# Row maxima of an attention layer, stacked in two halves of the heads

### What does this kernel compute?

```python
q = (x @ Wq).reshape(b, n, 2 * H, D).transpose(0, 2, 1, 3) * D ** (-0.5)   # H = 8, D = 8
k = (x @ Wk).reshape(b, n, 2 * H, D).transpose(0, 2, 1, 3)
v = (x @ Wv).reshape(b, n, H, 2 * D).transpose(0, 2, 1, 3)
scores = jnp.einsum('bhqd,bhkd->bhqk', q, k)
attn = jax.nn.softmax(scores, axis=-1).reshape(b, H, 2, n, n)
lam = jnp.exp(jnp.sum(lq1 * lk1)) - jnp.exp(jnp.sum(lq2 * lk2)) + lam_init
w_diff = attn[:, :, 0] - lam * attn[:, :, 1]
o = jnp.einsum('bhqk,bhkd->bhqd', w_diff, v)
```

### What does the change do?

VectorE splits the maxima before they are turned, as 128 x 32 values for each half of the heads, in four operations, after row maxima 32 (block 7) and 64 (block 13). TensorE turns the three bf16 parts of a half together, by a matmul with a bf16 identity. ScalarE copies each turned half (24 x 512) out of PSUM. Each half has three DMAs of its own into q_stack. Transposed score 0 waits for the first half, transposed score 32 for the second.

```diff
--- before.py
+++ after.py
@@ -1281,8 +1281,12 @@
     RP = 8
     pt = sb("probs_T", [P, RP, T])
     mx = sb("row_max", [P, TJ, SH])
-    nm = sb("minus_max", [SH, T])
-    nmp = sb("minus_max_parts", [SH, PARTS, T], BF16)
+
+    HH = SH // 2
+    mr = sb("max_rest", [P, TJ, HH])
+    mp = sb("max_parts", [P, 2, TJ, PARTS, HH], BF16)
+    nmp = sb("minus_max_parts", [PARTS * HH, 2, T], BF16)
+    ident_b = sb("ident_b", [P, P], BF16)
     ot = sb("out_T", [P, T])
     rc = sb("out_recip", [P, TJ, GH])
     t0 = sb("out_0", [P, TJ, 2, VD])
@@ -1309,7 +1313,7 @@
     set_vec = sem("l1_set_vec")
     set_act = sem("l1_set_act")
     set_pe = sem("l1_set_pe")
-    SET_VEC = 9
+    SET_VEC = 10
     def hold(eng):
 
         eng.sem_inc(passed, 1)
@@ -1334,9 +1338,10 @@
 
     s_ready = signal("tensor", "s_ready", AT, lead=LEAD + 2)
     maxed = signal("vector", "maxed", AT, lead=LEAD + 2)
-    m_turned = signal("tensor", "m_turned")
-    m_done = signal("vector", "m_done", 5)
-    m_stacked = signal("sync", "m_stacked", 16 * PARTS)
+    m_split = signal("vector", "m_split", 8)
+    m_turned = signal("tensor", "m_turned", 2)
+    m_copied = signal("scalar", "m_copied", 2)
+    m_stacked = [signal("sync", f"m_stacked{e}", 16 * PARTS) for e in range(2)]
 
     st_ready = signal("tensor", "st_ready", AT)
     exped = signal("scalar", "exped", AT)
@@ -1416,14 +1421,14 @@
                              q_in[k:k + 1, :, heads, :].broadcast_to([PARTS, HD, GH, T]))\
                     .then_inc(stacked[g].sem, 16)
 
-        def stack_max(s, b):
+        def stack_max(s, b, e):
             sp.wait_ge(pv_done.sem, pv_done.at(s - 2))
+            hold(sp)
+            sp.wait_ge(m_copied.sem, m_copied.at(s, e + 1))
+            hold(sp)
             for k in range(PARTS):
-                hold(sp)
-                sp.wait_ge(m_done.sem, m_done.at(s, (2, 4, 5)[k]))
-                hold(sp)
-                sp.dma_start(qs[KR + k:KR + k + 1, b, :, :], nmp[:, k, :]).then_inc(m_stacked.sem, 16)
-
+                sp.dma_start(qs[KR + k:KR + k + 1, b, HH * e:HH * (e + 1), :], nmp[HH * k:HH * (k + 1), e, :])\
+                    .then_inc(m_stacked[e].sem, 16)
 
         sp.wait_ge(set_vec, SET_VEC)
         hold(sp)
@@ -1436,14 +1441,16 @@
         save(1, 1)
         for g in range(HG):
             load(1, 1, g)
-        stack_max(0, 0)
+        for e in range(2):
+            stack_max(0, 0, e)
         with sp.Fori(0, NB // 2) as m:
             for b in range(2):
                 s = 2 * m + b
+                stack_max(s + 1, 1 - b, 0)
                 save(s + 2, b)
                 for g in range(HG - 1):
                     load(s + 2, b, g)
-                stack_max(s + 1, 1 - b)
+                stack_max(s + 1, 1 - b, 1)
                 load(s + 2, b, HG - 1)
         if out is not None:
             for s in range(NB):
@@ -1454,7 +1461,8 @@
         sp.wait_ge(qk_saved.sem, qk_saved.at(NB + 1))
         for g in range(HG):
             sp.wait_ge(stacked[g].sem, stacked[g].at(NB + 1))
-        sp.wait_ge(m_stacked.sem, m_stacked.at(NB))
+        for e in range(2):
+            sp.wait_ge(m_stacked[e].sem, m_stacked[e].at(NB))
 
     @block.tensor
     def _(pe):
@@ -1483,7 +1491,7 @@
 
         def project_v(s, b):
 
-            pe.wait_ge(m_done.sem, m_done.at(s, 1))
+            pe.wait_ge(m_copied.sem, m_copied.at(s))
             for j in range(TJ):
                 last = nc.tensor.matmul(p_m[:, j * P:(j + 1) * P], xT[:, b, j * P:(j + 1) * P], W("wv"),
                                         start=True, stop=True)
@@ -1497,20 +1505,25 @@
             nc.tensor.matmul(p_s[i % 3][:, :], qs[0:KR, b, h, j * P:(j + 1) * P], ks[0:KR, b, h, :],
                              start=True, stop=True).then_inc(s_ready.sem, 1)
 
-        def turn_max(s):
-
-            pe.wait_ge(maxed.sem, maxed.at(s))
-            pe.wait_ge(qk_read.sem, qk_read.at(s + 1))
-            pe.wait_ge(ao_read.sem, ao_read.at(s - 2))
+        def turn_max(s, e):
+            pe.wait_ge(m_split.sem, m_split.at(s, 4 * (e + 1)))
+            if e == 0:
+                pe.wait_ge(qk_read.sem, qk_read.at(s + 1))
+            else:
+                pe.wait_ge(m_copied.sem, m_copied.at(s, e))
+                pe.wait_ge(ao_read.sem, ao_read.at(s - 2))
             for j in range(TJ):
-                last = nc.tensor.transpose(p_m[0:SH, j * P:(j + 1) * P], mx[:, j, :], ident)
+                last = nc.tensor.matmul(p_m[0:PARTS * HH, j * P:(j + 1) * P],
+                                        mp[:, e, j, :, :].rearrange("p k h -> p (k h)"), ident_b[:, :],
+                                        start=True, stop=True)
             last.then_inc(m_turned.sem, 1)
 
         def score_T(s, b, i):
 
             g, j, h = place(i)
-            if i == 0:
-                pe.wait_ge(m_stacked.sem, m_stacked.at(s))
+            if i % (AT // 2) == 0:
+                half = m_stacked[i // (AT // 2)]
+                pe.wait_ge(half.sem, half.at(s))
             pe.wait_ge(exped.sem, exped.at(s, i - 1))
             nc.tensor.matmul(p_st[i % 2][:, :], ks[:, b, h, j * P:(j + 1) * P], qs[:, b, h, :],
                              start=True, stop=True).then_inc(st_ready.sem, 1)
@@ -1538,7 +1551,7 @@
         def turn_heads(s, last_step):
             pe.wait_ge(h_scaled.sem, h_scaled.at(s, H_NORM))
             if not last_step:
-                pe.wait_ge(qk_read.sem, qk_read.at(s + 3))
+                pe.wait_ge(m_copied.sem, m_copied.at(s + 2, 1))
             ogf = og[:, :, :].rearrange("p (j h) d -> p j (h d)", j=TJ)
             for j in range(TJ):
                 last = nc.tensor.transpose(p_m[:, j * P:(j + 1) * P], ogf[:, j, :], ident)
@@ -1560,8 +1573,8 @@
                 project_qk(s, b, (4, 5).index(n))
 
         def prepare1(s, b, n):
-            if n == 13:
-                turn_max(s)
+            if n in (7, 13):
+                turn_max(s, (7, 13).index(n))
             if n == 15:
                 project_v(s, b)
 
@@ -1631,6 +1644,11 @@
             act.wait_ge(qk_rest1.sem, qk_rest1.at(s))
             nc.scalar.activation(qkp[:, :, 1, :], qk[:, :, :], ACT.Copy).then_inc(qk_part2.sem, 1)
 
+        def m_copy(s, e):
+            act.wait_ge(m_turned.sem, m_turned.at(s, e + 1))
+            act.wait_ge(m_stacked[e].sem, m_stacked[e].at(s - 1))
+            nc.scalar.activation(nmp[:, e, :], p_m[0:PARTS * HH, :], ACT.Copy).then_inc(m_copied.sem, 1)
+
         def v_copy(s, b):
             act.wait_ge(v_ready.sem, v_ready.at(s))
             act.wait_ge(pv_done.sem, pv_done.at(s - 2))
@@ -1666,6 +1684,8 @@
                 part2(s)
 
         def prepare1(s, b, n):
+            if n in (7, 13):
+                m_copy(s, (7, 13).index(n))
             if n == 15:
                 v_copy(s, b)
 
@@ -1713,6 +1733,7 @@
         nc.vector.memset(og[:, :, :], 0.0).then_inc(set_vec, 1)
         nc.vector.memset(ones[:, :], 1.0).then_inc(set_vec, 1)
         nc.vector.memset(minus_half[:, :], -0.5).then_inc(set_vec, 1)
+        nc.vector.tensor_copy(ident_b[:, :], ident).then_inc(set_vec, 1)
         dve.wait_ge(set_vec, SET_VEC)
         dve.wait_ge(set_pe, 1)
 
@@ -1747,22 +1768,23 @@
             g, j, h = place(i)
             dve.wait_ge(s_ready.sem, s_ready.at(s, i + 1))
             if i == 0:
-                dve.wait_ge(m_turned.sem, m_turned.at(s - 1))
+                dve.wait_ge(m_split.sem, m_split.at(s - 1))
             nc.vector.tensor_reduce(mx[:, j, h:h + 1], p_s[i % 3][:, :], AX.X, ALU.max).then_inc(maxed.sem, 1)
 
-        def split_max(s):
-
-            dve.wait_ge(m_turned.sem, m_turned.at(s))
-            dve.wait_ge(m_stacked.sem, m_stacked.at(s - 1))
-            nc.vector.tensor_scalar(nm[:, :], p_m[0:SH, :], -1.0, None, ALU.mult).then_inc(m_done.sem, 1)
-            dve.wait_ge(m_done.sem, m_done.at(s, 1))
-            nc.vector.tensor_copy(nmp[:, 0, :], nm[:, :]).then_inc(m_done.sem, 1)
-            dve.wait_ge(m_done.sem, m_done.at(s, 2))
-            nc.vector.tensor_tensor(nm[:, :], nm[:, :], nmp[:, 0, :], ALU.subtract).then_inc(m_done.sem, 1)
-            dve.wait_ge(m_done.sem, m_done.at(s, 3))
-            nc.vector.tensor_copy(nmp[:, 1, :], nm[:, :]).then_inc(m_done.sem, 1)
-            dve.wait_ge(m_done.sem, m_done.at(s, 4))
-            nc.vector.tensor_tensor(nmp[:, 2, :], nm[:, :], nmp[:, 1, :], ALU.subtract).then_inc(m_done.sem, 1)
+        def split_max(s, e):
+            own = mx[:, :, HH * e:HH * (e + 1)]
+            dve.wait_ge(maxed.sem, maxed.at(s, AT // 2 * (e + 1)))
+            dve.wait_ge(m_turned.sem, m_turned.at(s - 1, e + 1))
+            hold(dve)
+            nc.vector.tensor_scalar(mp[:, e, :, 0, :], own, -1.0, None, ALU.mult).then_inc(m_split.sem, 1)
+            dve.wait_ge(m_split.sem, m_split.at(s, 4 * e + 1))
+            nc.vector.scalar_tensor_tensor(out=mr[:, :, :], in0=own, scalar=-1.0, in1=mp[:, e, :, 0, :],
```

(10 more changed lines are left out.)

### What did one profiled run look like?

The page is one execution under the profiler, slowest core; times in us unless marked ns, Lnnn a source line. Parts: engine busy times, 40 slices in busy tenths (PEclk is TensorE's granted clock), DMA queues, the critical chain, the costliest instruction groups (busy, mean ns, idle before and its releaser), DMA issues. The chain is left out here.

```text
span 4169.3 us, 52633 instructions
## 1 busy us (share of the span) xinstructions
PE 3619.8 (87%) x12456; PEld 1279.6 (31%) x12456; DVE 3346.0 (80%) x5035; ACT 2370.6 (57%) x3622; POOL 2397.8 (58%) x1611
## 2 busy tenths in 40 slices
PE   6888888888888888888874889999999969999998
PEld 2222222222222222222221233333333324444444
DVE  6999999999999999999951888878888856566655
ACT  4767667676667766677641366666666633333332
POOL 3888888888888888888851122212222224444444
PEclk8898998989889899898987799989999879999999
DMA  4111211112111021110111111111111122322231
GB/s 148 62 57 36 71 62 61 57 35 71 62 66 57 31 71 62 66 61 31 66 51 57 60 45 62 40 54 53 40 62 54 40 72 86 121 96 87 88 122 57
DMA packets 146903, 268.68 MB, mean 64 GB/s; under 512 B 16574, under 2 KB 40014, under 8 KB 146286
## 3 DMA queue, kind: packets, MB, share of 16 engines
q1 hardware_dynamic: 146670, 266.62, 19.3%
HBM read 226.23 MB, written 38.34 MB: 63 GB/s over the span
## 5 line engine op out<-in xcount | busy, mean ns | idle before, releaser
L1067 POOL TENSOR_TENSOR state<-state,c_rep 128x1024 f32<-128x1024 f32 x512 | 1202.0, 2362 | 304.3 <-DVE state L915 289.6
L915 DVE TENSOR_TENSOR_SCAN state<-decay,p_drive 128x1024 f32<-128x1024 f32 x512 | 1170.7, 2286 | 60.0 <-DVE p_drive L907 17.7
L1751 DVE TENSOR_REDUCE row_max<-p_scores 128x1 f32<-128x512 f32 x1088 | 685.4, 680 | 158.7 <-PE p_scores L1497 156.7
L1645 ACT ACTIVATE probs_T<-p_scores_T 128x512 f32<-128x512 f32 x1024 | 563.8, 597 | 341.7 <-PE p_scores_T L1515 336.8
L726 ACT ACTIVATE decay<-dt_rep,a_neg 128x511 f32<-128x511 f32 x1030 | 672.1, 711 | 80.5 <-DVE state L915 78.7
L907 DVE TENSOR_TENSOR p_drive<-dtu_rep,p_b 128x1024 f32<-128x1024 f32 x512 | 627.3, 1225 | 61.5 <-issue 17.3
L472 PE MATMUL p_y<-state,w 128*32 128x512 f32 x2064 | 611.9, 675 | 44.3 <-DVE u L886 44.2
L2498 POOL TENSOR_TENSOR gated<-gated,route_rep 128x512 f32<-128x512 f32 x256 | 325.2, 1276 | 304.0 <-ACT gated L2240 297.6
L1497 PE MATMUL p_scores<-k_stack,q_stack 72*128 72x512 bf16 x1088 | 453.0, 429 | 32.3 <-DMA q_stack<-q_k_scratch 19.4
L1515 PE MATMUL p_scores_T<-q_stack,k_stack 75*128 75x512 bf16 x1024 | 412.9, 413 | 56.2 <-DMA q_stack<-minus_max_parts 44.3
L745 ACT ACTIVATE ffn_raw<-p_ffn,w 128x512 f32<-128x512 f32 x208 | 142.5, 685 | 528.8 <-PE p_ffn L532 257.4
(11 more groups left out here) (230 smaller groups left out, 4583.9 us busy)
## 6 DMA issues: line engine op xcount, KB each, us to landing
route_rep<-route_scratch SPq DMA_DIRECT2D x256, 256.0 KB, 4.7
c_rep<-c_scratch SPq DMA_DIRECT2D x136, 256.0 KB, 3.0
dt_rep<-dt_scratch SPq DMA_DIRECT2D x130, 256.0 KB, 3.1
dtu_rep<-dt_scratch SPq DMA_DIRECT2D x130, 256.0 KB, 3.0
k_stack<-q_k_scratch SPq DMA_DIRECT2D x216, 96.0 KB
q_stack<-q_k_scratch SPq DMA_DIRECT2D x216, 96.0 KB
dt_scratch<-dt_dtu SPq DMA_DIRECT2D x34, 512.0 KB, 3.9
q_k_scratch<-q_k_parts SPq DMA_DIRECT2D x36, 384.0 KB, 2.8
```

Of the source, the lines that this page charges most:

```text
L915: nc.vector.tensor_tensor_scan(flat(pair(hs, j)), flat(pair(dA, j)), flat(p_dr[:, :, :]), 0.0, ALU.mult, ALU.add).then_inc(scanned.sem, 1)
L1067: nc.gpsimd.tensor_tensor(pair(hs, j), pair(hs, j), crep[:, j % NG0, :].unsqueeze(1).broadcast_to([P, 2, T]), ALU.mult)\
L1645: nc.scalar.activation(pt[:, i % RP, :], p_st[i % 2][:, :], ACT.Exp).then_inc(exped.sem, 1)
L1751: nc.vector.tensor_reduce(mx[:, j, h:h + 1], p_s[i % 3][:, :], AX.X, ALU.max).then_inc(maxed.sem, 1)
```

### What were the times without the change?

| what | value |
|---|---|
| time, median of 3 | 4172.75 us (4157.46 to 4176.79) |
| profiled execution, its own time | 4171.08 us |
| its span | 4169.3 us |
| TensorE matmuls busy | 3619.8 us (87%) |
| VectorE busy | 3346.0 us (80%) |
| ScalarE busy | 2370.6 us (57%) |
| mean granted TensorE clock | 0.904 |

### What happened to the run time?

New time over old: 1.0036, so close to no change.

| | median us | runs |
|---|---|---|
| before | 4172.68 (4157.46 to 4177.47) | 10 |
| after | 4185.61 (4176.53 to 4202.06) | 10 |

The ratio is 1.0036, with a 95% interval of 1.0019 to 1.0052: slower by about 13 us, where 4115 us had been forecast. The profiled execution of the changed kernel took 4176.53 us, its span is 4174.7 us.

The account below looks back on a forecast made before the run. VectorE's row maxima were taken to pace blocks 0 to 12, ScalarE's four exponentials blocks 13 to 15, with a wait at each turn. Gains of 45 + 24 - 11 = 58 us gave 4115 us, range 4070 to 4148.

Parts of the forecast that it names:

- The wait at the turn goes, 45 us: At the turn to the next sequence, TensorE's wait for the stacked maxima should vanish: 16 x 2.8 = 45 us gained.
- the clock gives back 24 us: Behind the turn, most of the slow-clock stretch should go; 1.5 us counted per turn, 24 us in all.
- The new split costs four small operations of at most 0.24 us in block 7: Block 7, on VectorE's path: four small split operations, at most 0.24 us each, about 0.7 us.
- the 3.7 us of the old split: VectorE's old split, 3.7 us, lay where VectorE had slack, so its end was to give nothing.
- About 0.7 us net per sequence for the new work, 11 us in all: Splits, ScalarE's copies and TensorE's turns: 0.7 to 1.3 us per sequence, taken as 0.7 net, 11 us lost.
- TensorE stays busy through the turn, so the clock holds: At the turn, TensorE kept busy should remove most of the slow stretch, 3 to 4 us per turn, 1.5 counted.
- The strongest way to a slower kernel: Clock falls anyway, wait moves to blocks 7 and 13, copies and splits add 1.4 us per sequence: 4195 us; slower 0.02.

### Why was the prediction wrong?

The forecast was 4115 us (range 4070 to 4148); the changed kernel took 4185.61 us against 4172.68, a ratio of 1.0036. The main cause is that the split of the first half, placed in block 7, runs while GpSimd works on q_k, and VectorE is held up by it for 1.5 us in every sequence. With GpSimd made to start after the split and nothing else changed, the kernel took 4144.65 us, a ratio of 0.9921 to the kernel before: 41 us less than the changed kernel, where the whole loss was 13 us.

- **The wait at the turn goes, 45 us, and the clock gives back 24 us.** This nearly held as a price. The kernel before with the stacking and the wait left out took 4112.32 us against 4178.58 us, 66 us less, where the two terms gave 69, though 9 of the 66 lie at the start of the layer. The changed kernel shows most of it: the block at the turn fell from 6.75 to 4.59 us at full clock, and over the profiled execution the 15 turns took 47 us less and the four blocks behind them 9 less, 56 together. The 45 us counted 16 waits of one size, 2.8 us; the 35.3 us in 12 turns that it was read from are 2.9 each. The first of them, 7.61 us ahead of the first transposed score, did not go; it grew to 12.67 us.
- **The new split costs four small operations of at most 0.24 us in block 7.** This is the step that failed. Three of the four took 0.18 to 0.19 us, but the first took 1.66 us in block 7 and 0.18 us in block 13. It ended 0.04 us after GpSimd's 2.13 us subtraction on q_k. Block 7 grew by 1.83 us, and by 0.35 us once GpSimd started after the split. With the half moved to block 11, where GpSimd is idle, block 11 grew by the same 0.35 us and the kernel took 4131.02 us (ratio 0.9903).

  The cause shown is the overlap with this subtraction. Why it holds VectorE up, no run here shows. The Trainium skill, "SBUF — State Buffer", section "Who interferes with whom", says that copies, casts and `tensor_scalar` can enter a mode that takes the port pair shared with GpSimd, and that whoever comes first holds it for the whole instruction. The trace agrees for this pair: 1.66 us beside the subtraction, which had started 0.51 us earlier, and 0.17 us with GpSimd second. It does not agree for every GpSimd operation: in block 13 the same VectorE operation started 0.51 us into a 1.04 us one of GpSimd on 128 x 4 elements and took 0.18 us, so there, by the profile's times, nothing held it for the whole GpSimd instruction. What sets the two apart is open.

  The kernel before had a sign of the hold-up as well: its first cast of the negated maxima took 1.22 to 1.24 us in 16 of 17 cases, beside GpSimd's 1.26 us addition, and 0.41 us in the first, where GpSimd was idle. It lay on the chain to the stacked maxima; the prediction counted it in the 3.7 us of the old split and did not ask why it was three times the second cast.
- **About 0.7 us net per sequence for the new work, 11 us in all.** Too small even without the hold-up: block 7 costs 0.35 us, and block 13 grew from 2.88 us to 3.61 in every second sequence and to 3.96 in the others. There TensorE waits 0.70 or 1.03 us for VectorE's split, and ScalarE waits 0.67 or 1.02 us for the turned maxima and then copies them in 0.59 us. That is 1.1 to 1.4 us, or 17 to 23 us in 16 sequences.
- **The start of the layer was not in the sum.** ScalarE takes its instructions in order, and in the start its copy of the first half stood ahead of the second part of q and k of sequence 1, whose save, loads and the stacking behind them came 5 us later. The first transposed score came at 95.8 us after the layer's first VectorE operation, before the change at 90.5. With the order mended it came at 84.8 us and the kernel took 4172.53 us, 13 us less.
- **TensorE stays busy through the turn, so the clock holds.** Only in part. Behind the removed wait stood another: ScalarE sits idle for 2.2 to 3.4 us when its loop jumps back, at every second turn. The old wait covered it. Behind several of these turns the granted clock still fell from 1.00 to 0.50. With four sequences per pass in ScalarE's loop three gaps of seven were left and the kernel took 4161.58 us, 24 us less. The mean clock over 950 us of the attention was 0.92 before and 0.95 after, 0.97 with GpSimd after the split and 0.98 with the half at block 11.

The terms close in the profiled executions. The turns and the four blocks behind them gave 56 us. The new work in blocks 7 and 13 took 6 and 14 us of that. The hold-up took 37: 26 in block 7 itself and 11 in blocks 8 and 9, where the granted clock fell to 0.50 behind the stall in 7 of 16 sequences, and in none once GpSimd started after the split. That leaves the attention's blocks 0.7 us longer than before, and the start of the layer is 5.3 us longer.

The measured times agree as far as their intervals allow. From the kernel without the stacking (ratio 0.9857) to the changed one (1.0036) is 1.79%, or 75 us. The hold-up is 48 us by the ratios (1.0036 less 0.9921), 41 by the medians and 37 by the blocks. The start is 0.34%, 14 us, and the new work in blocks 7 and 13 is 17 to 23 us. Together that is 68 to 85 us. The gap at the loop's jump is no part of this sum, as the kernel without the stacking has it too.

The strongest way to a slower kernel had been put as waits of TensorE and ScalarE in blocks 7 and 13 for the splits in VectorE's order, at 4195 us. The waits were there (1.48 and 1.85 us in block 7), but in block 7 GpSimd was behind them. The prediction gave a slower kernel a chance of 0.02.

### What carries over to other kernels?

Before small VectorE operations are moved to another place, look at what GpSimd does there: a 0.18 us operation can cost what is left of a long one of GpSimd. Not every GpSimd operation does this, so look in a trace for an operation that takes longer at one place than at another. A wait that lets GpSimd go second is cheap where GpSimd has slack. When a wait that all engines share is taken away, ask of each engine what else it was doing meanwhile; here a loop's jump back was hidden in it. And read a steady-state gain against the first pass too, since an in-order engine can delay the start.

### What did the runs show of the hardware that was not expected?

- A TENSOR_SCALAR of 128 x 32 elements took 1.65 to 1.66 us in 16 of 34 cases, all with GpSimd's 2.13 us TENSOR_TENSOR on 128 x 1024 elements under way. In 16 of the other 18 a TENSOR_TENSOR of GpSimd on 128 x 4 elements (1.04 us) was under way, and it took 0.18 us.
- ScalarE's first operation after its loop jumped back came 2.2 to 3.4 us after the one before it, at six of seven jumps released by nothing in the profile, against 0.94 us without a jump; with a body twice as long the gap stood at three turns in place of seven.
- A stall of 1.5 us in block 7 cost more than itself: taking it away with one wait on GpSimd gained 41 us, where 16 times 1.48 us is 24. Another 11 us were in the blocks right behind it, where the granted clock had fallen in 7 of 16 sequences.
